# Fetching the experts' rows eight ahead instead of four, with shared semaphores, in a decoder layer on one core

## The chip, the core and the metric

The kernel runs on one core of a Trainium2 chip. A core has five engines with queues of their own: TensorE (PE, matrix products), VectorE (DVE), ScalarE (ACT), GpSimd (POOL) and SyncE (SP, which here only issues transfers). POOL issues the indirect transfers, whose rows are named by a list of indices. The metric is the device time of one execution in microseconds (us); lower is better.

## What is computed

A decoder layer on 4096 tokens (64 sequences of 64) of width 256, in float32, in three parts, each followed by `layernorm(x + part(x))`: windowed self-attention (16 heads), a latent cross-attention (16 heads), and a mixture of 16 experts. The change is in the third part. Cut to what matters, the reference of that part is:

```python
scores = sqrt(softplus(xt @ gate_w.T))
_, idx = top_k(scores + gate_b, 2)                 # two experts for each token
w = scores at idx, divided by their sum
pos = place of each token in its expert's queue    # places from CAP = 128 on are dropped
buf = zeros((16, 128, 256)).at[e, posc].add(x_pairs)
h = silu(einsum('ecd,eid->eci', buf, W1)) * einsum('ecd,eid->eci', buf, W3)    # I = 176
out = einsum('eci,edi->ecd', h, W2)
y = sum over the two choices of out[e, posc] * w
shared = (silu(xt @ Ws1.T) * (xt @ Ws3.T)) @ Ws2.T
x = layernorm(x + y + shared)
```

## The kernel before, in words

`decoder_layer` calls `local_attention`, `latent_attention` and `mixture` one after the other. In each, every engine has its own instruction list, and the lists meet in semaphores only. The change is in `mixture` (from L1497).

The mixture first routes: VectorE and GpSimd build a plan, of which `fetch_at` (which rows each expert takes, L2078) and `send_at` (where its results go, L2085) are lists of indices, one column of 128 for each expert. Meanwhile TensorE does the first 13 of 24 pieces of the shared expert's up projection (`up(q)`, L1801), one piece being 128 of its outputs for 512 tokens.

Then the 16 experts are taken in order, one expert in each iteration m of a loop that is written out on every engine:

- TensorE (L1894 to L1904): `turn_x(m+1)` transposes the rows fetched for the next expert (L1845), `expert_up(m)` makes its two hidden projections (L1854), `up(q)` does one more piece of the shared expert as long as pieces remain (11 of them, so in iterations 0 to 10), and `expert_down(m-1)` makes the output of the expert before (L1869).
- ScalarE (L1969 to L1981): `copy_x(m+1)` moves the transposed rows out of PSUM, `gate_expert(m)` does the SiLU, `copy_y(m-1)` moves the result, times its weight, into one of four slots `y_slot` (L1937). From m = 4 on `copy_y(m)` waits for `sent[m % 2]` to reach `16 * (m // 2)`: all sends of its parity up to m-2 have landed.
- VectorE multiplies the two projections (`gate_expert`, L2091).
- GpSimd (L1758 to L1779) has two kinds of indirect transfer. `fetch(e)` gathers 128 rows of `x` for expert e into `x_ex[:, e, :]`. The send of expert e waits for `y_copied`, and adds `y_slot` to the rows of `summed` in HBM. `x_ex` has a place for each of the 16 experts. The order is written out: fetches 0 to AHEAD-1, and then for each e the send of e and behind it the fetch of e + AHEAD.
- SyncE (L1658 to L1661) loads the experts' weights `packed[e]` for e = 3 to 15, 640 KB each, into a ring of 9 slots; from e = 9 on the load waits for `ex_down` of the expert that held the slot (e - 9, its down projection done). Each slot has its own semaphore `w_landed` (L1611).

When the last sends have landed, SyncE (L1662 to L1669) loads the two halves of `summed` back for eight groups of 512 tokens, three groups ahead; GpSimd adds them (`add_halves`, L1781), VectorE adds the shared expert's down projection (`down(g)` on TensorE, L1816) and takes moments, GpSimd makes the inverse deviation, ScalarE normalises, and SyncE stores.

The lines that decide who waits for a fetch are these:

```python
pe.wait_ge(ex_landed[m % AHEAD], 16 * (m // AHEAD + 1))          # L1847, turn_x(m)
pool.wait_ge(ex_landed[e % AHEAD], 16 * (e // AHEAD))            # L1760, fetch(e), e >= AHEAD
act.wait_ge(sent[m % 2], 16 * (m // 2))                          # L1941, copy_y(m), m >= SENDS
```

Of the kernel before, what the change touches and what calls it, by code (L numbers as in the profile page):

```python
# [705 lines left out]
RAWS = 4  # L706
# [4 lines left out]
def raw_weights(carried):  # L711

    return carried[:, 0:RAWS * WALL].rearrange("p (n w) -> p n w", n=RAWS)
# [783 lines left out]
def mixture(nc, x, summed, stored, packed, carried, rows_ahead, xT, logits, out):  # L1497
# [3 lines left out]
    E, CAP = 16, 128  # L1501
# [6 lines left out]
    FAR = 3.0 * TOKENS  # L1508
    LOW = -1e30
    CONSTS = 13 + E  # L1510
    AHEAD = 4
    ROUND = 4
    SECONDS = 3
    SENDS = 4
# [1 line left out]
    RING = RAWS - 1 + MORE  # L1516
    UPS = 4

    with ExitStack() as ctx:
# [3 lines left out]
        def sem(name):  # L1523
            return ctx.enter_context(nc.semaphore("m_" + name))
# [61 lines left out]
        def weights(n):  # L1586
            return raw_weights(carried)[:, n, :] if n < RAWS else more[:, n - RAWS, :]

        def w_up(n):

            return weights(n)[:, 0:W13].rearrange("p (c j i) -> p c j i", c=KC, j=3)
# [4 lines left out]
        def slot(e):  # L1596
            return 1 + e % RING

        def up_bank(g, j):
            return banks[:, (3 * g + j) % UPS, :]  # L1600

# [3 lines left out]
        def u_bank(m):  # L1605
            return banks[:, 6 + m % 2, 0:3 * P].rearrange("p (j t) -> p j t", j=3)
# [1 line left out]
        def down_bank(g, i):  # L1608
            return banks[:, 2 * (g % ROUND) + i, :]

        w_landed = [sem(f"w_landed{n}") for n in range(RING)]  # L1611
        ex_landed = [sem(f"ex_landed{n}") for n in range(AHEAD)]
        sent = [sem(f"sent{n}") for n in range(2)]
        back_in = [sem(f"back_in{n}") for n in range(SECONDS)]
        out_stored = [sem(f"out_stored{n}") for n in range(2)]
# [40 lines left out]
        @block.sync  # L1656
        def _(sp):
            for e in range(RAWS - 1, E):  # L1658
                if e >= RING:
                    sp.wait_ge(ex_down, e - RING + 1)  # L1660
                sp.dma_start(weights(slot(e)), packed[e, :, :]).then_inc(w_landed[slot(e) - 1], 16)  # L1661
            sp.wait_ge(up_filled, 3 * GROUPS)  # L1662
            for n in range(2):
                sp.wait_ge(sent[n], 16 * E // 2)
            for g in range(GROUPS):
                if g >= SECONDS:
                    sp.wait_ge(halves_added, g - SECONDS + 1)
                sp.dma_start(first[:, g, :, :], halves[0, g, :, :, :]).then_inc(back_in[g % SECONDS], 16)
                sp.dma_start(second[:, g % SECONDS, :, :], halves[1, g, :, :, :]).then_inc(back_in[g % SECONDS], 16)  # L1669
            for g in range(GROUPS):  # L1670
                sp.wait_ge(y_done, GROUP * (g + 1))
                if g >= 2:
                    sp.wait_ge(out_stored[g % 2], 16 * (g // 2))
                sp.dma_start(out_groups[g, :, :, :], y[:, g % ROUND, :, :]).then_inc(out_stored[g % 2], 16)
            for n in range(2):
                sp.wait_ge(out_stored[n], 16 * GROUPS // 2)

        @block.gpsimd
        def _(pool):
# [76 lines left out]
            pool.wait_ge(h_cleared, 2)  # L1756

            def fetch(e):  # L1758
                if e >= AHEAD:
                    pool.wait_ge(ex_landed[e % AHEAD], 16 * (e // AHEAD))  # L1760
                pool.indirect_dma_start(
                    out=x_ex[:, e, :], out_offset=None, in_=x[:, :],
                    in_offset=bass.IndirectOffsetOnAxis(ap=fetch_at[:, e:e + 1], axis=0)) \
                    .then_inc(ex_landed[e % AHEAD], 16)


            pool.wait_ge(stored, 32 * (TOKENS // UNIT))
            pool.wait_ge(targets_done, 1)
            for e in range(AHEAD):
                fetch(e)  # L1770
            pool.wait_ge(targets_done, 2)
            for e in range(E):
                pool.wait_ge(y_copied, e + 1)
                pool.indirect_dma_start(  # L1774
                    out=summed[:, :], out_offset=bass.IndirectOffsetOnAxis(ap=send_at[:, e:e + 1], axis=0),
                    in_=y_slot[:, e % SENDS, :], in_offset=None, bounds_check=2 * TOKENS - 1, oob_is_err=False,
                    compute_op=ALU.add).then_inc(sent[e % 2], 16)
                if e + AHEAD < E:
                    fetch(e + AHEAD)  # L1779
# [20 lines left out]
        def _(pe):  # L1800
            def up(q):  # L1801

                g, j = q // 3, q % 3
                if q >= UPS:

                    before_g, before_j = (q - UPS) // 3, (q - UPS) % 3
                    if before_j == 0:
                        pe.wait_ge(g_acted, 2 * before_g + 1)
                    else:
                        pe.wait_ge(h_done, 2 * before_g + before_j)  # L1810
                for c in range(KC):
                    last = pe.matmul(up_bank(g, j), w_up(0)[:, c, j, :], xT[:, c, BLOCK * g:BLOCK * (g + 1)],  # L1812
                                     start=(c == 0), stop=(c == KC - 1))
                last.then_inc(up_filled, 1)
# [29 lines left out]

            def turn_x(m):  # L1845

                pe.wait_ge(ex_landed[m % AHEAD], 16 * (m // AHEAD + 1))  # L1847
                if m >= 1:
                    pe.wait_ge(ex_copied, m)
                for c in range(KC):  # L1850
                    last = pe.transpose(x_bank[:, c * P:(c + 1) * P], x_ex[:, m, c * P:(c + 1) * P], ident[:, :])
                last.then_inc(ex_turned, 1)

            def expert_up(m):  # L1854

                pe.wait_ge(ex_copied, m + 1)
                if m >= RAWS - 1:
                    pe.wait_ge(w_landed[slot(m) - 1], 16 * (m // RING + (slot(m) >= RAWS)))
                if m >= 2:
                    pe.wait_ge(ex_gated, 2 * (m - 1))  # L1860
                else:
                    pe.wait_ge(route_act, 5)
                for j in range(3):
                    for c in range(KC):
                        last = pe.matmul(u_bank(m)[:, j, :], w_up(slot(m))[:, c, j, :], xT_ex[:, m % 2, c, :],  # L1865
                                         start=(c == 0), stop=(c == KC - 1))
                last.then_inc(ex_up, 1)
# [23 lines left out]
            for q in range(10, 13):  # L1891
                up(q)
            q = 13
            turn_x(0)  # L1894
            for m in range(E):
                if m + 1 < E:
                    turn_x(m + 1)
                expert_up(m)
                if q < 3 * GROUPS:
                    up(q)  # L1900
                    q += 1
                if m >= 1:
                    expert_down(m - 1)
# [10 lines left out]
        def _(act):  # L1914
            def gate_main(g):
                act.wait_ge(up_filled, 3 * g + 1)
                nc.scalar.activation(h_sh[:, 0, BLOCK * g:BLOCK * (g + 1)], up_bank(g, 0), ACT.Silu).then_inc(g_acted, 1)

            def gate_rest(g):
                act.wait_ge(up_filled, 3 * g + 3)  # L1920
                nc.scalar.activation(h_sh[0:64, 1, BLOCK * g:BLOCK * (g + 1)], up_bank(g, 2)[64:P, :], ACT.Silu) \
                    .then_inc(g_acted, 1)
# [209 lines left out]
def decoder_layer(nc, a, out):  # L2132

    def scratch(name, rows):
        return nc.dram_tensor(name, [rows, DIM], F32).ap()

    x1, x2 = scratch("x1", TOKENS), scratch("x2", TOKENS)
    summed = scratch("summed", 2 * TOKENS)
    packed = nc.dram_tensor("packed", [EXPERTS + 1, P, WALL], F32).ap()
    with ExitStack() as ctx:  # L2140

        carried = ctx.enter_context(nc.sbuf_tensor("carried", [P, CARRIED], F32))[:, :]
        rows_ahead = ctx.enter_context(nc.sbuf_tensor("rows_ahead", [P, GROUP * DIM], F32))[:, :]
        local_attention(nc, a["x"], a["xT"], a["attn_Wq"], a["attn_Wk"], a["attn_WvT"], a["attn_Wo"],
                        a["xattn_W_qrT"], a["xattn_W_krT"], carried, rows_ahead, x1,
                        (a["W1T"], a["W3T"], a["W2T"]), (a["Ws1T"], a["Ws3T"], a["Ws2T"]), packed)
        xT = ctx.enter_context(nc.sbuf_tensor("x2T", [P, KC, TOKENS], F32))[:, :, :]
        logits = ctx.enter_context(nc.sbuf_tensor("logits", [P, TOKENS // P, 2, EXPERTS], F32))[:, :, :, :]
        rows = ctx.enter_context(nc.sbuf_tensor("rows", [P, PAIRS, DIM], F32))[:, :, :]
        stored = ctx.enter_context(nc.semaphore("rows_stored"))  # L2150
        latent_attention(nc, x1, a["ctx"], a["rope"], a["xattn_Wq"], a["xattn_w_kc_qT"], a["xattn_w_kc_kv"],
                         a["xattn_WoT"], packed, a["gate_wT"], a["gate_b"], carried,
                         rows_ahead, xT, logits, rows, stored, x2, summed)
        mixture(nc, x2, summed, stored, packed, carried, rows_ahead, xT, logits, out)
# [45 lines left out]
```

## Time and profile before

| | us |
|---|---|
| median of 3 runs | 1587.91 |
| lowest and highest | 1587.76, 1593.17 |
| the profiled execution, its whole time | 1586.07 |
| the span of its instructions | 1584.3 |

All rows come from one profiled execution. Its span runs from the first to the last instruction; its whole time is 1.8 us more. Starts are in microseconds from the span's start. "PE" rows are matmuls, "PEld" rows the loads of their stationary operand, which overlap. A row of the timeline gives the start, the duration, engine and line, what was written from what, how many instructions are merged in it, and in brackets how long the engine sat idle before, and what ended that. "issue" is time in which the engine waited for nothing that the profile shows. A transfer's row on POOL is the time that POOL needs to issue it; it lands later. In the pages' slices each digit is a share in tenths.

### The profile page before, as it was taken

How to read it: one execution, taken by the hardware profiler on the slowest of the kernel's cores; microseconds unless marked ns; L12 is line 12 of the kernel's file. 1: busy time of each engine (PE TensorE's matmuls, PEld its weight loads, DVE VectorE, ACT ScalarE, POOL GpSimd, SP SyncE). 2: the span in 40 equal slices, each digit the busy share in tenths (PEclk: the TensorE clock that was granted, in tenths of full speed). 3: DMA queues.
4: the chain of work that ended last, by engine and by line, in shares of the span. 5: the costliest groups of instructions: out<-in, count | busy, mean ns of one | idle time of the engine just before them, and what ended most of it. 6: DMA issues, size and time to landing. Idle time of an engine off the chain costs nothing. (4 is left out here: it accounts for less than half of the span.)

```text
span 1584.3 us, 38532 instructions
## 1 busy us (share of the span) xinstructions
PE 1480.6 (93%) x15044; PEld 1407.9 (89%) x15044; DVE 929.6 (59%) x1716; ACT 799.1 (50%) x1400; POOL 378.2 (24%) x407
## 2 busy tenths in 40 slices
PE   7999999999999999999999998789999999768882
PEld 5999999999999999999999997679999999736572
DVE  4555555555555555555555546158888888772116
ACT  4565465455455456555545545145665656422314
POOL 1110110110110110110110110034444444263445
PEclk9999999999999999999999998799999999978996
DMA  6201101101101011011011013551222222322555
GB/s 212 55 1 49 37 11 48 33 14 48 29 19 48 22 26 48 13 34 48 8 40 48 0 41 84 130 132 49 73 73 73 73 73 63 117 104 60 126 135 221
DMA packets 102288, 99.62 MB, mean 63 GB/s; under 512 B 27104, under 2 KB 95456, under 8 KB 102240
## 3 DMA queue, kind: packets, MB, share of 16 engines
q1 hardware_dynamic: 99168, 94.75, 20.5%
q0 software_dynamic: 3072, 4.20, 1.7%
q8 instruction: 34, 0.56, 0.1%
q14 instruction: 14, 0.11, 0.0%
HBM read 74.46 MB, written 34.21 MB: 69 GB/s over the span
## 5 line engine op out<-in xcount | busy, mean ns | idle before, releaser
L624 DVE TENSOR_TENSOR a_mix_lo<-a_ps_mix,a_mix_hi 128x512 fp32r<-128x512 f32 x256 | 174.1, 691 | 223.5 <-ACT a_mix_hi L503 223.3
L428 PE MATMUL a_ps_qk<-a_xT_hi,a_wqk_hi 128*128 128x256 f32 x1024 | 297.6, 291 | 2.3 <-POOL a_xT_lo L298 2.2
L428 PE MATMUL a_ps_qk<-a_xT_hi,a_wqk_lo 128*128 128x256 f32 x1024 | 289.3, 283 | 0.0
L428 PE MATMUL a_ps_qk<-a_xT_lo,a_wqk_hi 128*128 128x256 f32 x1024 | 289.0, 282 | 0.0
L384 PE MATMUL a_ps_out<-a_wvo,a_mix_lo 128*128 128x256 f32 x1024 | 286.0, 279 | 0.0
L382 PE MATMUL a_ps_out<-a_wvo,a_mix_hi 128*128 128x256 f32 x1024 | 286.0, 279 | 0.0
L383 PE MATMUL a_ps_out<-a_wvo,a_mix_hi 128*128 128x256 f32 x1024 | 285.6, 279 | 0.0
L475 ACT ACTIVATE carried<-a_ps_qk 128x512 f32<-128x512 f32 x256 | 152.6, 596 | 256.2 <-PE a_ps_qk L428 254.3
L503 ACT ACTIVATE a_mix_hi<-a_ps_mix 128x512 fp32r<-128x512 f32 x256 | 148.5, 593 | 175.7 <-PE a_ps_mix L368 174.9
L306 POOL TENSOR_TENSOR a_x_hl<-carried,a_x_hl 64x1024 fp32r<-64x1024 f32 x32 | 77.2, 2412 | 535.4 <-ACT a_x_hl L517 535.3
L428 PEld LDWEIGHTS a_ps_qk<-a_xT_hi,a_wqk_hi 128*128 128x128 f32 x1024 | 195.4, 191 | 4.9 <-issue 2.6
L428 PEld LDWEIGHTS a_ps_qk<-a_xT_lo,a_wqk_hi 128*128 128x128 f32 x1024 | 195.6, 191 | 0.0
L428 PEld LDWEIGHTS a_ps_qk<-a_xT_hi,a_wqk_lo 128*128 128x128 f32 x1024 | 195.5, 191 | 0.0
L383 PEld LDWEIGHTS a_ps_out<-a_wvo,a_mix_hi 128*128 128x128 f32 x1024 | 193.2, 189 | 0.0
L384 PEld LDWEIGHTS a_ps_out<-a_wvo,a_mix_lo 128*128 128x128 f32 x1024 | 192.8, 188 | 0.0
L382 PEld LDWEIGHTS a_ps_out<-a_wvo,a_mix_hi 128*128 128x128 f32 x1024 | 192.6, 188 | 0.0
L367 PE MATMUL a_ps_mix<-a_pT_hi,a_x_hl 128*128 128x256 f32 x512 | 139.4, 294 | 1.9 <-DVE a_mix_lo L624 1.2
L368 PE MATMUL a_ps_mix<-a_pT_lo,a_x_hl 128*128 128x256 f32 x512 | 133.0, 283 | 0.0
L592 DVE TENSOR_TENSOR a_s_sb<-a_ps_s,a_mask 128x512 f32<-128x512 f32 x64 | 44.0, 688 | 127.0 <-PE a_ps_s L337 126.8
L367 PEld LDWEIGHTS a_ps_mix<-a_pT_hi,a_x_hl 128*128 128x128 f32 x512 | 97.4, 190 | 12.8 <-issue 7.8
L616 DVE TENSOR_TENSOR a_pT_lo<-a_ps_s,a_pT_hi 64x512 fp32r<-64x512 f32 x128 | 87.8, 686 | 26.4 <-ACT a_pT_hi L489 24.5
L990 POOL TENSOR_TENSOR l_s_sb<-l_s_sb,l_inv_sum 128x512 f32<-128x512 f32 x64 | 68.0, 1084 | 132.0 <-DVE l_inv_sum L1386 132.0
(251 smaller groups left out, 3217.0 us busy)
## 6 DMA issues: line engine op xcount, KB each, us to landing
carried<-x SPq DMA_DIRECT2D x32, 256.0 KB, 4.2
m_more<-packed SPq DMA_DIRECT2D x10, 640.0 KB, 4.8
carried<-packed SPq DMA_DIRECT2D x7, 640.0 KB, 4.5
a_xT_raw<-xT SPq DMA_DIRECT2D x16, 256.0 KB, 2.8
a_y_and_res<-x SPq DMA_DIRECT2D x16, 256.0 KB, 2.8
x<-a_y_and_res SPq DMA_DIRECT2D x16, 256.0 KB, 2.2
l_x_nat<-x SPq DMA_DIRECT2D x16, 256.0 KB, 2.9
l_x_res<-x SPq DMA_DIRECT2D x16, 256.0 KB, 3.2
```

What stands on the lines that cost most here:

```text
L306: pool.tensor_tensor(x_hl[rows, 1 - e, :, :], x_raw[rows, :, :], x_hl[rows, e, :, :].bitcast(F32), ALU.subtract).then_inc(x_lo_done, 1)
L367: pe.matmul(dst, x_hl[:, e, 2 * p + b, cols], pT_hi[:, e, p, b, :, :], start=True, stop=False)
L368: last = pe.matmul(dst, x_hl[:, e, 2 * p + b, cols], pT_lo[:, e, p, b, :, :], start=False, stop=True)
L382: pe.matmul(ps_out[:, p, 0, :], mix_hi[:, j % RING, hp, :], wvo[:, k, 0, :], start=start, stop=False)
L383: pe.matmul(ps_out[:, p, 0, :], mix_hi[:, j % RING, hp, :], wvo[:, k, 1, :], start=False, stop=False)
L384: last = pe.matmul(ps_out[:, p, 0, :], mix_lo[:, j % RING, hp, :], wvo[:, k, 0, :], start=False, stop=stop)
L428: last = pe.matmul(dst, w, v[:, c, :], start=(n == 0), stop=(n == 3 * KC - 1))
L475: nc.scalar.activation(qk[:, hh, :, :], ps_qk[:, hh % 2, :, :], ACT.Copy).then_inc(qk_copied, 1)
L503: nc.scalar.activation(mix_hi[:, j % RING, :, :].rearrange("d h (b q) -> d h b q", b=2), src, ACT.Copy).then_inc(mix_hi_done, 1)
L616: dve.tensor_tensor(pT_lo[rows, e, p, :, :, :], src, pT_hi[rows, e, p, :, :, :].bitcast(F32), ALU.subtract).then_inc(pT_lo_done, 1)
L624: dve.tensor_tensor(lo, src, hi, ALU.subtract).then_inc(mix_lo_done, 1)
L990: pool.tensor_tensor(s_sb[:, half, p, :, :], s_sb[:, half, p, :, :], inv_sum[:, half, p, :].unsqueeze(2).to_broadcast([P, HS, SEQ]), ALU.m ...
```

## The change

`AHEAD` goes from 4 to 8, so that fetches 0 to 7 stand ahead of the first send, and then the fetch of e + 8 stands behind the send of e. Two fetches (2n and 2n+1) share one of four semaphores `ex_landed`; `turn_x(m)` waits for both fetches of its pair, and `fetch(e)` for e of 8 and more waits until the pair four pairs before has landed. The weights of three experts in a row share one of three semaphores `w_landed`; `expert_up(m)` waits for all loaded weights of its three (m = 9 for those of 9, 10 and 11; m = 12 for 12, 13 and 14). The loads of the weights, their slots and what each load waits for stay.

```diff
--- before.py
+++ after.py
@@ -1508,7 +1508,7 @@
     FAR = 3.0 * TOKENS
     LOW = -1e30
     CONSTS = 13 + E
-    AHEAD = 4
+    AHEAD = 8
     ROUND = 4
     SECONDS = 3
     SENDS = 4
@@ -1596,6 +1596,10 @@
         def slot(e):
             return 1 + e % RING
 
+        def weights_count(e):
+
+            return 16 * sum(1 for n in range(RAWS - 1, E) if n // 3 % 3 == e // 3 % 3 and n // 3 <= e // 3)
+
         def up_bank(g, j):
             return banks[:, (3 * g + j) % UPS, :]
 
@@ -1608,8 +1612,8 @@
         def down_bank(g, i):
             return banks[:, 2 * (g % ROUND) + i, :]
 
-        w_landed = [sem(f"w_landed{n}") for n in range(RING)]
-        ex_landed = [sem(f"ex_landed{n}") for n in range(AHEAD)]
+        w_landed = [sem(f"w_landed{n}") for n in range(3)]
+        ex_landed = [sem(f"ex_landed{n}") for n in range(AHEAD // 2)]
         sent = [sem(f"sent{n}") for n in range(2)]
         back_in = [sem(f"back_in{n}") for n in range(SECONDS)]
         out_stored = [sem(f"out_stored{n}") for n in range(2)]
@@ -1658,7 +1662,7 @@
             for e in range(RAWS - 1, E):
                 if e >= RING:
                     sp.wait_ge(ex_down, e - RING + 1)
-                sp.dma_start(weights(slot(e)), packed[e, :, :]).then_inc(w_landed[slot(e) - 1], 16)
+                sp.dma_start(weights(slot(e)), packed[e, :, :]).then_inc(w_landed[e // 3 % 3], 16)
             sp.wait_ge(up_filled, 3 * GROUPS)
             for n in range(2):
                 sp.wait_ge(sent[n], 16 * E // 2)
@@ -1756,12 +1760,14 @@
             pool.wait_ge(h_cleared, 2)
 
             def fetch(e):
+
+                n = e // 2
                 if e >= AHEAD:
-                    pool.wait_ge(ex_landed[e % AHEAD], 16 * (e // AHEAD))
+                    pool.wait_ge(ex_landed[n % 4], 32 * (n // 4))
                 pool.indirect_dma_start(
                     out=x_ex[:, e, :], out_offset=None, in_=x[:, :],
                     in_offset=bass.IndirectOffsetOnAxis(ap=fetch_at[:, e:e + 1], axis=0)) \
-                    .then_inc(ex_landed[e % AHEAD], 16)
+                    .then_inc(ex_landed[n % 4], 16)
 
 
             pool.wait_ge(stored, 32 * (TOKENS // UNIT))
@@ -1844,7 +1850,7 @@
 
             def turn_x(m):
 
-                pe.wait_ge(ex_landed[m % AHEAD], 16 * (m // AHEAD + 1))
+                pe.wait_ge(ex_landed[m // 2 % 4], 32 * (m // AHEAD + 1))
                 if m >= 1:
                     pe.wait_ge(ex_copied, m)
                 for c in range(KC):
@@ -1855,7 +1861,7 @@
 
                 pe.wait_ge(ex_copied, m + 1)
                 if m >= RAWS - 1:
-                    pe.wait_ge(w_landed[slot(m) - 1], 16 * (m // RING + (slot(m) >= RAWS)))
+                    pe.wait_ge(w_landed[m // 3 % 3], weights_count(m))
                 if m >= 2:
                     pe.wait_ge(ex_gated, 2 * (m - 1))
                 else:
```

## Rows read from the trace of the kernel before

**Rows 1.** The page: span, busy time by engine, and one line of its DMA issues.

```profile
span 1584.3 us, 38532 instructions
...
PE 1480.6 (93%) x15044; PEld 1407.9 (89%) x15044; DVE 929.6 (59%) x1716; ACT 799.1 (50%) x1400; POOL 378.2 (24%) x407
...
m_more<-packed SPq DMA_DIRECT2D x10, 640.0 KB, 4.8
```

**Rows 2.** Who waited for whom, 1446 to 1530 us: total, times, longest.

```profile
PEld m_banks L1851 <- DMA m_routing<-x,m_fetch_at: 21.0, 11, 3.8
...
PE m_banks L1851 <- DMA m_routing<-x,m_fetch_at: 16.5, 9, 3.4
...
ACT m_y_slot L1942 <- DMA summed<-m_y_slot,m_send_at: 2.6, 1, 2.6
```

**Rows 3.** Timeline of PE, ACT and POOL, iterations 1 and 2, and the first fetches.

```profile
1442.26 0.97 POOL L1761 DMA_INDIRECT m_routing<-x,m_fetch_at  x1 [0.30 <-issue]
...
1444.78 0.94 POOL L1761 DMA_INDIRECT m_routing<-x,m_fetch_at  x1 [0.30 <-issue]
...
1446.07 0.38 PE L1851 MATMUL m_banks<-m_ident,m_routing 128*128 128x128 f32 x2
...
1450.59 0.38 PE L1851 MATMUL m_banks<-m_ident,m_routing 128*128 128x128 f32 x2
...
1454.73 0.38 PE L1851 MATMUL m_banks<-m_ident,m_routing 128*128 128x128 f32 x2
...
1454.93 0.47 ACT L1942 ACTIVATE m_y_slot<-m_banks,m_w_slot 128x256 f32<-128x256 f32 x1 [0.27 <-PE m_banks L1877]
...
1456.33 1.63 POOL L1774 DMA_INDIRECT summed<-m_y_slot,m_send_at  x1 [10.61 <-ACT m_y_slot L1942]
...
1458.26 1.00 POOL L1761 DMA_INDIRECT m_routing<-x,m_fetch_at  x1 [0.30 <-issue]
1459.07 0.47 ACT L1942 ACTIVATE m_y_slot<-m_banks,m_w_slot 128x256 f32<-128x256 f32 x1 [0.27 <-PE m_banks L1877]
1460.38 1.59 POOL L1774 DMA_INDIRECT summed<-m_y_slot,m_send_at  x1 [1.12 <-ACT m_y_slot L1942]
```

**Rows 4.** Timeline of PE, iteration 3 and the start of iteration 4.

```profile
1462.46 0.44 PE L1851 MATMUL m_banks<-m_ident,m_routing 128*128 128x128 f32 x2 [3.42 <-DMA m_routing<-x,m_fetch_at]
...
1468.33 0.38 PE L1851 MATMUL m_banks<-m_ident,m_routing 128*128 128x128 f32 x2
```

**Rows 5.** Stretches: length; busy PE, PEld, DVE, ACT, POOL; PE clock, DMA share, GB per s.

```profile
1458.00:1463.00 5.00, 1.58 (x10) 1.12 (x9) 0.00 (x0) 1.14 (x3) 3.32 (x3) 1.00 0.82 198
1463.00:1468.00 5.00, 5.00 (x19) 3.30 (x18) 0.74 (x3) 0.86 (x3) 0.26 (x1) 0.66 0.23 47
...
1506.00:1522.00 16.00, 10.02 (x71) 8.62 (x72) 1.44 (x6) 4.88 (x14) 9.32 (x7) 1.00 0.36 56
```

**Rows 6.** Timeline of the last experts.

```profile
1519.91 0.44 PE L1851 MATMUL m_banks<-m_ident,m_routing 128*128 128x128 f32 x2 [1.82 <-DMA m_routing<-x,m_fetch_at]
...
1522.39 1.50 PE L1865 MATMUL m_banks<-m_xT_ex,m_more 128*128 128x128 f32 x12
...
1522.59 0.47 ACT L1942 ACTIVATE m_y_slot<-m_banks,m_w_slot 128x256 f32<-128x256 f32 x1 [0.29 <-PE m_banks L1877]
...
1523.89 1.57 POOL L1774 DMA_INDIRECT summed<-m_y_slot,m_send_at  x1 [2.88 <-ACT m_y_slot L1942]
...
1526.04 1.55 POOL L1774 DMA_INDIRECT summed<-m_y_slot,m_send_at  x1 [0.58 <-issue]
...
1527.82 0.47 ACT L1942 ACTIVATE m_y_slot<-m_banks,m_w_slot 128x256 f32<-128x256 f32 x1 [2.55 <-DMA summed<-m_y_slot,m_send_at]
1529.07 1.55 POOL L1774 DMA_INDIRECT summed<-m_y_slot,m_send_at  x1 [1.47 <-ACT m_y_slot L1942]
```

**Rows 7.** The view of line 1774 (sends): from issue to landing.

```profile
DMA to landing us min/median/max: 3.8/3.9/4.7
```

**Rows 8.** The view of line 1761 (fetches): from issue to landing.

```profile
DMA to landing us min/median/max: 2.7/2.8/4.2
```

## The prediction

> **What bounds the kernel now.** The page says that the span is 1584.3 us, and that PE is busy for 93% of it [rows 1]; that is an average, and the change touches only the experts' stretch near the end. So I read next who waited for whom from 1446 to 1530 us. The reader is to see that TensorE waits there for fetches, in its weight loads 11 times for 21.0 us and in its matmuls 9 times for 16.5 us (the two overlap, so they aren't added), and that ScalarE waits once, 2.6 us, for a send [rows 2]. The timeline then gives the rhythm. Where TensorE isn't held up, iterations 1 and 2 start at 1450.59 and 1454.73: **4.14 us an expert** with its piece of the shared expert. Iteration 3 should start at 1454.73 + 4.14 = 1458.87; its transpose runs at 1462.46 after 3.42 us of waiting for fetch 4, and iteration 4 starts 5.87 us after that [rows 3, 4].
>
> Fetch 4 is late because it stands on POOL behind the send of expert 0: that send needs the copy of 1454.93, starts at 1456.33, and fetch 4 at 1458.26 [rows 3]. This closes a loop: copy e, send e, fetch e+4, transpose e+4 in iteration e+3, whose last work is the down projection of e+2, and copy e+2. So two experts go round in one send issue, one fetch to landing (2.7 to 4.2 us [rows 8]) and one iteration. Copy 1 starts at 1459.07 and copy 15 at 1527.82 [rows 3, 6]: 68.75 us for 14 experts, 4.91 each.
>
> **What the change removes.** With eight ahead, fetch e+8 hangs on copy e, and its transpose belongs to the iteration that ends in the down projection of e+6. The loop has six experts in it, not two. Fetch 9 (the later of the pair 8, 9) takes the place of fetch 5, behind send 1 of 1460.38: issued at 1460.38 + 1.59 + 0.30 = 1462.27, landed by 1466.5 at the 4.2 of rows 8. Iteration 7, which wants it, starts at 1454.73 + 5 x 4.14 = 1475.43. Fetch 15, the last, follows send 7: copy 7 starts at 1454.93 + 7 x 4.14 = 1483.91, its send 1.31 to 1.40 later, the fetch 1.89 after that, landed by 1491.4; iteration 13 wants it at about 1496.8. Both have 5 us or more in hand, so no fetch is waited for.
>
> **What it adds.** Four more fetches stand ahead of send 0. A fetch takes (1444.78 - 1442.26) / 2 = 1.26 us of POOL in a row of them, so fetches 4 to 7 run from 1446.0 to 1451.1; send 0 can't start before 1456.33 anyway [rows 3]. Cost 0, with 5 us of cover. The pair wait makes `turn_x(0)` (1446.07) wait for fetch 1, issued at 1442.26 and landed at 1445.1 by the median of 2.8: cost 0, or 0.4 with the longest landing, 4.2 [rows 3, 8]. Later pairs have the 5 us above. In `fetch(e)` the wait for pair (e-8) is for rows that TensorE has long transposed. The number of fetches, sends and loads is as before, and the queue of SyncE is unchanged; past the wait nothing new is queued.
>
> The weights' shared waits: load 11 needs the down projection of 2, which ends iteration 3, at 1463.0 in the new rhythm, and takes 4.8 us [rows 1]; iteration 9 wants it at 1483.7. Load 14 starts after down 5 (1475.4) and lands by 1480.2; iteration 12 wants it at 1494.4. Cost 0, with over 13 us of cover.
>
> **What is late next.** In iterations 0 to 10 it is TensorE. Iteration 11 would start at 1454.73 + 9 x 4.14 = 1491.99, and copy 9, which comes 0.20 behind the start of an iteration as copy 0 does [rows 3], at 1492.19. POOL keeps up: send 1.59, gap 0.30, fetch 0.99, and 0.58 ahead of a send that is ready [rows 3, 6] are 3.46 us, under 4.14. Copy m also waits for the landing of send m-2, given two iterations, 8.28 us, less the 1.31 to 1.40 from copy to send: it has 6.9 us, and the longest landing was 4.7 [rows 7].
>
> Iterations 11 to 15 have no shared piece. TensorE needs 1522.39 - 1519.91 = 2.48 us for one [rows 6]; what ends last is the send. From copy 13 to its send are 1.30 us, from that to copy 15 3.93 (landing and wake): **5.23 us for two experts**, 2.62 each [rows 6]. Copies 11, 13 and 15 hang on copy 9 through three such turns: 1492.19 + 3 x 5.23 = 1507.88. The even ones (10 at 1494.7, then 12 and 14) end at 1505.1, in time for the last down projection, about 1.1 us. POOL's sends, 2.15 us apart where two followed closely [rows 6], have room.
>
> **The sum.** The last copy moves from 1527.82 to 1507.88: **-19.9 us**. What follows (send 15, the reload, the adds, the moments, the stores) hangs on the last send, takes its 1584.3 - 1529.07 = 55.2 us as before, and moves with it; the shared expert's down projection on TensorE starts behind the last expert and moves by as much. The profiled execution would go from 1586.07 to 1566.1. The median shown is 1587.91, 1.8 above it; I take the sum off the median: **1568.0 us**.
>
> Bounds: if sends weren't waited for, TensorE would set copy 15 at 1492.19 + 6 x 2.48 = 1507.1, 0.8 less; an offset of the medians may be 2 us either way. If sends land in 4.7 at the end too, three turns cost 3 x 0.8 = 2.4 more; one slow iteration (5.87 for 4.14) costs 1.7; the pair wait 0.4. That is 1565 to 1573, and the sum stays inside.
>
> **The rivals.**
>
> *A. The sends land later.* More fetches in flight share the transfer engines with the sends and the weights, and the stretch is a quarter shorter. For it: the DMA share was 0.82 from 1458 to 1463 us, when weights, fetches and sends met [rows 5]. Against: no landing was over 4.7 [rows 7], the seven weight loads behind `ex_down` are done by 1485, and the turns that count come after 1492. If landings grew to 6 us, iterations up to 10 would still hide them (6.9), and three turns would cost 3 x 2.1 = 6.3 us: 1574. Chance 0.09.
>
> The Trainium skill bears on this: DMA: Bandwidth & Descriptors, section SWDGE vs HWDGE vs iDMA, says that only one software queue is allocated, so that a send would stand in its rings behind every fetch issued before it. By this rule A is what eight ahead gives at the start; no run shows yet what an eight-deep queue does. Apart from that rule, the rows say that fetch 7 is issued at 1449.8 and lands by 1454.0, ahead of send 0, and from then on each send has one fetch ahead of it as now.
>
> *B. TensorE's clock falls.* From 1463 to 1468 us, after the wait of 3.42, the granted clock was 0.66 (partly at 1.2 GHz), and that iteration took 5.87. Against: with less idle time, iterations 1 and 2 ran in 4.14, and the end without shared pieces had 1.00 from 1506 to 1522, in spite of waits of 1.8 us [rows 4, 5, 6]. Were all iterations from 3 to 10 slow, 8 x 1.73 = 13.8 us come back, and some 2 more of the last five: 1584. Chance 0.03.
>
> *C. It doesn't do what it says.* If another wait of POOL or TensorE keeps the fetches where they are (the pair before, a three of weights that lands late), the time stays at 1588 give or take 3. The margins above speak against it. Chance 0.04.
>
> *D. Slower.* `copy_y(m)` on ScalarE waits for send m-2, and behind it there stand the copy of the next rows and the gate. A turn of two experts is the landing plus 5.23 - 3.84 = 1.39 us, the landing being 3.84 within rows 7's 3.8 to 3.9. Over the 7 turns from copy 1 to copy 15 it equals the present 68.75 us when a landing takes 68.75 / 7 - 1.39 = 8.4 us; from there on the kernel is slower. At 10 us the stretch is 7 x 11.39 = 79.7, +11: 1599. For: nothing but the engines' share of 0.82. Against: twice the longest landing seen. Chance 0.03.
>
> **How the numbers follow.** Forecast 0.81, A 0.09, B 0.03, C 0.04, D 0.03. About 0.5% (8 us) is what a measurement of this kernel can tell from no change. Faster by more: the forecast and A, 0.90, and of B and C 0.01. Within: 0.06. Slower: D, 0.03. The range takes the bounds and most of A: 1563 to 1575.
>
> **What would show it.** No wait of L1851 for a fetch but a fraction of a microsecond at the first; iterations 1 to 10 at 4.14; the last five copies about 2.6 apart with ScalarE waiting for sends some three to five times; the last send at 1509; the tail 55 us long. It is wrong if landings of line 1774 reach 6 us, if the granted clock is under 0.9 between 1460 and 1508, if POOL's sends stand behind fetches, or if a weights wait appears at L1865 in iteration 9 or 12.

## The result, and the profile after

| | before | after |
|---|---|---|
| median, us | 1588.69 (4 runs) | 1571.55 (4 runs) |
| lowest and highest | 1587.76, 1593.17 | 1567.32, 1577.12 |
| the profiled execution | 1586.07 | 1577.12 |
| its span | 1584.3 | 1575.3 |

The ratio after to before is 0.9879, 95% interval 0.9853 to 0.9906: 1588.69 x 0.0121 = 19.2 us faster, or 1.2%. A second timing gave 0.9887 (0.9866 to 0.9909). The two profiled executions differ by 9.0 us only; the traces show what the other 10 us are.

The view of who waited for whom, 1446 to 1530 us, changed kernel (total, times, longest), in the rows that answer to [rows 2]:

```profile
POOL summed L1780 <- ACT m_y_slot L1948: 25.6, 14, 6.5
...
ACT m_y_slot L1948 <- PE m_banks L1883: 8.2, 11, 2.0
ACT m_y_slot L1948 <- DMA summed<-m_y_slot,m_send_at: 7.5, 5, 4.0
...
PE m_banks L1857 <- ACT m_xT_ex L1934: 0.8, 1, 0.8
```

No row of L1857 (the transpose, L1851 before) waits for a fetch any more; 21.0 and 16.5 us stood there. ScalarE's wait for sends has grown from 2.6 us once to 7.5 us in five, the longest 4.0: this is what is late next.

The timeline of the changed kernel, TensorE's transposes and ScalarE's copies out (the answer to [rows 3, 4, 6]):

```profile
1459.75 0.38 PE L1857 MATMUL m_banks<-m_ident,m_routing 128*128 128x128 f32 x2
...
1463.89 0.38 PE L1857 MATMUL m_banks<-m_ident,m_routing 128*128 128x128 f32 x2
...
1464.10 0.47 ACT L1948 ACTIVATE m_y_slot<-m_banks,m_w_slot 128x256 f32<-128x256 f32 x1 [0.27 <-PE m_banks L1883]
...
1468.04 0.38 PE L1857 MATMUL m_banks<-m_ident,m_routing 128*128 128x128 f32 x2
...
1468.24 0.47 ACT L1948 ACTIVATE m_y_slot<-m_banks,m_w_slot 128x256 f32<-128x256 f32 x1 [0.27 <-PE m_banks L1883]
...
1501.16 0.38 PE L1857 MATMUL m_banks<-m_ident,m_routing 128*128 128x128 f32 x2
...
1501.36 0.47 ACT L1948 ACTIVATE m_y_slot<-m_banks,m_w_slot 128x256 f32<-128x256 f32 x1 [0.27 <-PE m_banks L1883]
...
1503.79 0.47 ACT L1948 ACTIVATE m_y_slot<-m_banks,m_w_slot 128x256 f32<-128x256 f32 x1 [0.29 <-PE m_banks L1883]
...
1506.81 0.47 ACT L1948 ACTIVATE m_y_slot<-m_banks,m_w_slot 128x256 f32<-128x256 f32 x1 [0.89 <-DMA summed<-m_y_slot,m_send_at]
...
1508.89 0.47 ACT L1948 ACTIVATE m_y_slot<-m_banks,m_w_slot 128x256 f32<-128x256 f32 x1 [0.54 <-DMA summed<-m_y_slot,m_send_at]
...
1511.87 0.47 ACT L1948 ACTIVATE m_y_slot<-m_banks,m_w_slot 128x256 f32<-128x256 f32 x1 [1.10 <-DMA summed<-m_y_slot,m_send_at]
```

Iterations start at 1459.75, 1463.89, 1468.04 and so on to 1501.16: ten steps of 4.14, where iteration 3 before took 5.87 [rows 4]. Copies 0 to 9 are 4.14 apart (1464.10 to 1501.36). From there the last six come at 2.43, 3.02, 2.08, 2.98, 2.05 and, the last, 4.50. From copy 0 to copy 15 are 1518.42 - 1464.10 = **54.3 us** against 1527.82 - 1454.93 = **72.9** before: -18.6.

The end of that stretch on POOL and SyncE:

```profile
1513.12 1.55 POOL L1780 DMA_INDIRECT summed<-m_y_slot,m_send_at  x1 [1.43 <-ACT m_y_slot L1948]
...
1513.92 0.47 ACT L1948 ACTIVATE m_y_slot<-m_banks,m_w_slot 128x256 f32<-128x256 f32 x1 [0.95 <-DMA summed<-m_y_slot,m_send_at]
...
1515.17 1.55 POOL L1780 DMA_INDIRECT summed<-m_y_slot,m_send_at  x1 [0.50 <-issue]
...
1518.42 0.47 ACT L1948 ACTIVATE m_y_slot<-m_banks,m_w_slot 128x256 f32<-128x256 f32 x1 [4.02 <-DMA summed<-m_y_slot,m_send_at]
1519.67 1.55 POOL L1780 DMA_INDIRECT summed<-m_y_slot,m_send_at  x1 [2.94 <-ACT m_y_slot L1948]
```

Send 13 goes out at 1513.12, and copy 15 starts at 1518.42 when it has landed, 5.30 us later; the same step took 3.93 before [rows 6]. The trace has 5.2 us from the issue of send 13 to its landing, and 3.7 or 3.8 for sends 10, 11, 12, 14 and 15 around it. From the last send at 1519.67 to the span's end are 55.6 us, 55.2 before.

The landings, in the views of the sends' line and of the fetches' line, which answer to [rows 7, 8]:

```profile
DMA to landing us min/median/max: 3.7/3.9/5.4
```

```profile
DMA to landing us min/median/max: 2.7/2.8/5.8
```

Medians stay at 3.9 and 2.8, while the longest have grown from 4.7 to 5.4 and from 4.2 to 5.8. The stretches of the changed kernel (columns as in [rows 5]):

```profile
1350.00:1378.00 28.00, 24.51 (x296) 23.90 (x296) 23.29 (x49) 13.87 (x25) 9.37 (x11) 0.88 0.17 53
...
1430.00:1446.00 16.00, 15.72 (x62) 13.66 (x62) 5.24 (x4) 0.60 (x1) 7.42 (x7) 0.50 0.00 1
1446.00:1456.00 10.00, 9.61 (x22) 4.79 (x21) 2.32 (x8) 1.39 (x4) 5.46 (x6) 0.67 0.19 55
1464.00:1502.00 38.00, 38.00 (x207) 28.02 (x206) 8.98 (x25) 15.92 (x44) 22.26 (x17) 1.00 0.74 180
```

The experts' shared part ran at a granted clock of 1.00 with a DMA share of 0.74. But ahead of the experts, where nothing changed, the clock was 0.88, then 0.50 and 0.67, and copy 0 came at 1464.10 instead of 1454.93: 9.2 us late. The first fetch was late already, at 1449.01 instead of 1440.74. So -18.6 in the stretch, +9.2 ahead of it and +0.4 behind make the -9.0 of the two spans. Whether those 9.2 us belong to the change had to be settled by a second profile of each kernel.

### The profile page after: what moved, and what is told of

Read it like the earlier page. It is cut to its first block and busy times, and to the rows that moved or that the text cites. A ratio compares the mean times of both kernels' runs of the same rounds, so it can differ in the third digit from the quotient of the medians.

```text
span 1575.3 us, 38532 instructions
## 1 busy us (share of the span) xinstructions
PE 1485.2 (94%) x15044; PEld 1414.8 (90%) x15044; DVE 929.5 (59%) x1716; ACT 798.8 (51%) x1400; POOL 378.3 (24%) x407
```

## The experiments

The theory is this: the fetches were late by their place in POOL's order, and the loop from a copy to a fetch and back holds AHEAD - 2 experts; once it is slack, TensorE sets 4.14 us an expert, and in the last five the landing of sends does. In every trace I read the start of copy 0, the stretch from copy 0 to copy 15, and the tail from the last send to the span's end.

| run | copy 0 | stretch | tail | span |
|---|---|---|---|---|
| before | 1454.93 | 72.9 | 55.2 | 1584.3 |
| before, second profile | 1455.30 | 74.5 | 55.2 | 1586.3 |
| after | 1464.10 | 54.3 | 55.6 | 1575.3 |
| after, second profile | 1454.55 | 54.5 | 54.5 | 1564.8 |
| fetch part alone | 1461.09 | 54.7 | 55.6 | 1572.6 |
| weights' part alone | 1463.01 | 74.9 | 56.3 | 1595.4 |
| 3 ahead | 1456.27 | 161.8 | 56.0 | 1675.3 |
| 5 ahead | 1460.77 | 54.5 | 55.3 | 1571.8 |
| 6 ahead | 1456.56 | 53.2 | 57.2 | 1568.2 |
| 8 ahead, own semaphores | 1460.50 | 54.7 | 55.9 | 1572.3 |
| 16 ahead | 1455.38 | 52.8 | 55.5 | 1565.0 |
| 4 send semaphores | 1454.32 | 50.9 | 56.9 | 1563.5 |
| the same, stores between loads | 1456.07 | 50.9 | 50.1 | 1558.4 |
| the same again | 1463.07 | 50.9 | 50.1 | 1565.4 |

**Both kernels again.** No edit.

> The kernel before, profiled a second time. Copy 0 started at 1454.93 in its first profile and at 1464.10 in that of the changed kernel. Theory (that start wanders from execution to execution, by TensorE's clock ahead of the experts, whatever the kernel): here it lies anywhere from 1454 to 1464, and the stretch from copy 0 to copy 15 is 71 to 76 us. Rival (the change makes the routing later): the kernel before stays within 1 us of 1454.9.

> The changed kernel again, timed in five rounds. Theory: copy 0 between 1454 and 1464, the stretch 53 to 56 us, ratio to the kernel before 0.985 to 0.990 (18.6 us in 1588 is 0.988). Rival (the later copy 0 belongs to the change): copy 0 at 1462 or later again, ratio 0.993 or above.

Measured: copy 0 at 1455.30 in the kernel before, at 1454.55 in the changed one. The first of these is what its rival expected (within 1 us of 1454.9), so no trace of the kernel before has a late start; it is the changed kernel's own early start that shows that the change does not bring one with it. With nearly equal starts the spans are 1586.3 and 1564.8 (1584.3 in the first profile of the kernel before, so 19.5 to 21.5 us less), and the stretch went from 74.5 to 54.5. The ratio over five rounds was 0.9887. The stretches of the changed kernel's second profile, ahead of the experts:

```profile
1350.00:1378.00 28.00, 24.26 (x258) 23.43 (x258) 22.16 (x44) 14.35 (x27) 7.55 (x8) 1.00 0.24 77
...
1430.00:1446.00 16.00, 16.00 (x57) 9.74 (x56) 4.51 (x10) 1.53 (x4) 6.57 (x6) 0.71 0.08 25
1446.00:1456.00 10.00, 9.17 (x56) 7.03 (x56) 2.33 (x6) 3.96 (x11) 3.47 (x5) 1.00 0.27 70
```

Set against the first profile, in the same stretches of time, the clock is 1.00 where it was 0.88, 0.71 where it was 0.50, and 1.00 where it was 0.67. The instructions in them are the same code, but in the late execution displaced by the lateness itself. It had begun ahead of the mixture: the last L1417 of the latent attention, which no edit touches, ran at 1381.55 in the early execution and at 1386.88 in the late one. The fetch part alone, the weights' part alone, five ahead, eight with own semaphores and the last run of the table started copy 0 at 1460.5 to 1463.1 too; the others at 1454.3 to 1456.6. Starts this far apart would account for most of the spread of unprofiled executions, 1588.2 to 1596.6 in 11 runs of the kernel before on one chip; that it is the same cause there is not shown.

**The two parts by themselves.** The fetch part alone keeps the nine weight semaphores:

```diff
-        w_landed = [sem(f"w_landed{n}") for n in range(3)]
+        w_landed = [sem(f"w_landed{n}") for n in range(RING)]
-                sp.dma_start(weights(slot(e)), packed[e, :, :]).then_inc(w_landed[e // 3 % 3], 16)
+                sp.dma_start(weights(slot(e)), packed[e, :, :]).then_inc(w_landed[slot(e) - 1], 16)
-                    pe.wait_ge(w_landed[m // 3 % 3], weights_count(m))
+                    pe.wait_ge(w_landed[slot(m) - 1], 16 * (m // RING + (slot(m) >= RAWS)))
```

> The change's fetch part alone (eight ahead, two to a semaphore; the weights keep their nine semaphores). The stretch from copy 0 to copy 15 was 72.9 us before and 54.3 after. Theory (the fetch loop is all of it): 53 to 56 us, total as the whole change, 1566 to 1574. Rival (the shared weight semaphores give or take something): the stretch differs from 54.3 by over 2 us, and a wait of L1865's counterpart for a weight load shows in one of the two kernels.

The weights' part alone is the changed kernel with `AHEAD = 4` and one semaphore to a fetch:

```diff
-    AHEAD = 8
+    AHEAD = 4
-        ex_landed = [sem(f"ex_landed{n}") for n in range(AHEAD // 2)]
+        ex_landed = [sem(f"ex_landed{n}") for n in range(AHEAD)]
-                    pool.wait_ge(ex_landed[n % 4], 32 * (n // 4))
+                    pool.wait_ge(ex_landed[e % AHEAD], 16 * (e // AHEAD))
-                    .then_inc(ex_landed[n % 4], 16)
+                    .then_inc(ex_landed[e % AHEAD], 16)
-                pe.wait_ge(ex_landed[m // 2 % 4], 32 * (m // AHEAD + 1))
+                pe.wait_ge(ex_landed[m % AHEAD], 16 * (m // AHEAD + 1))
```

> The change's weight part alone (four fetches ahead, one semaphore each; three weights to a semaphore). Theory: the stretch stays at 72 to 74 us and the total at 1586 to 1593, as before. Rival (the weights' part carries some of the gain or of its shortfall): over 2 us off in the stretch.

Measured: the fetch part has a stretch of 54.7 and a ratio of 0.9896 (0.9854 to 0.9938), 1574.78 in the median, 0.8 above the total expected; the weights' part has a stretch of 74.9, 0.9 over the range expected, and a ratio of 1.0005 (0.9979 to 1.0031). The second profile of the kernel before has 74.5. So the fetches carry the gain, and the shared weight semaphores cost nothing that shows.

**How far ahead.** The same edit with `AHEAD = 3`, `5` and `6`:

> Three fetches ahead. Theory (a loop of AHEAD minus 2 experts, 10.5 us round with a shared piece and 8.7 without, as the chain of before shows): copy e+1 hangs on copy e, so 9 x 10.5 + 4 x 8.7 + 2 x 2.6 = 134 us from copy 0 to copy 15, total about 1650. Rival (each fetch ahead gives its linear share of 18.6 / 4 = 4.6 us): 77.5 us in the stretch, total about 1593.

> Five fetches ahead, one semaphore each. Theory: three experts share a round of 10.5 us, 3.5 each, under TensorE's 4.14, and 2.9 each in the last five against 2.6: the stretch is 54 to 57 us, so nearly all of the gain is there with one more fetch ahead, total 1567 to 1576. Rival (linear share): 68 us in the stretch, total about 1584.

> Six fetches ahead, one semaphore each. Theory: four experts to a round of 10.5 us is 2.6 each, under TensorE's 4.14 and level with the sends' 2.6 at the end: the stretch from copy 0 to copy 15 is 53 to 55.5 us, as with eight. Rival (linear share of the 18.6 us): 63.6 us.

Five ahead gave 54.5 and six 53.2, both in the theory's range; a linear share would have been 68 and 63.6. So one more fetch ahead than before already gives all of it, as a round of 10.5 us over three experts is under 4.14 each. Five is at the edge: its trace still has three weight loads that wait for a fetch, 1.7 us the longest, where six and eight have none. In exchange ScalarE waits less for sends there, 3.2 us instead of 7.5.

Three ahead gave 161.8, where the theory said 134 and the linear rival 77.5. The direction and kind are the theory's (13 waits for fetches), the size is not. One round, in the timeline of that kernel:

```profile
1507.29 0.47 ACT L1947 ACTIVATE m_y_slot<-m_banks,m_w_slot 128x256 f32<-128x256 f32 x1 [0.27 <-PE m_banks L1882]
1508.60 1.59 POOL L1779 DMA_INDIRECT summed<-m_y_slot,m_send_at  x1 [10.30 <-ACT m_y_slot L1947]
1510.49 0.99 POOL L1766 DMA_INDIRECT m_routing<-x,m_fetch_at  x1 [0.30 <-issue]
...
1513.36 0.69 PE L1856 MATMUL m_banks<-m_ident,m_routing 128*128 128x128 f32 x2 [6.11 <-DMA m_routing<-x,m_fetch_at]
...
1513.84 2.77 PE L1870 MATMUL m_banks<-m_xT_ex,m_more 128*128 128x128 f32 x12
...
1520.70 0.47 ACT L1947 ACTIVATE m_y_slot<-m_banks,m_w_slot 128x256 f32<-128x256 f32 x1 [3.48 <-PE m_banks L1882]
```

```profile
1500.00:1540.00 40.00, 21.58 (x73) 15.58 (x74) 2.81 (x8) 5.81 (x15) 7.74 (x6) 0.71 0.27 69
```

From copy 4 of 1507.29 to copy 5 at 1520.70 are 13.41 us. Copy to send 1.31, send to fetch 1.89, fetch to transpose 2.87 are as in the chain before; but from the transpose to the copy it takes 7.34 us, where an iteration has 4.34 (4.14 + 0.20) in the changed kernel. The granted clock is 0.71 over the window of 40 us, and 0.50 (1.2 GHz) from 1513.30 to 1516.00, right after the 6.11 us of waiting: the twelve matmuls of the hidden projections took 2.77 us there, and 1.50 in the changed kernel at 1.00. With the shared piece behind them (3.40 us instead of 1.88) and the transposes this is the 3.0 us. The step that failed in this expectation is that I priced the round with TensorE at its full rate: here a wait cost its own length and the slower clock behind it.

**Sixteen ahead.** All fetches stand ahead of send 0, two to a semaphore (8 of them).

```diff
-    AHEAD = 8
+    AHEAD = 16
-                    .then_inc(ex_landed[n % 4], 16)
+                    .then_inc(ex_landed[n], 16)
-                pe.wait_ge(ex_landed[m // 2 % 4], 32 * (m // AHEAD + 1))
+                pe.wait_ge(ex_landed[m // 2], 32)
```

> All 16 fetches ahead of the first send, two to a semaphore. The burst takes 16 x 1.26 = 20.2 us of POOL, so send 0 starts some 5 us after its copy instead of 1.3. Theory (a late send is hidden while copy m waits only for send m-2, and TensorE sets the pace): POOL catches up at about 2.2 us a send, the stretch is 53 to 56 us, landings of sends stay under 5.5. Rival A (a deep queue delays the sends behind it): sends land in 6 us or more and the stretch grows over 57.

The timeline of POOL in that kernel:

```profile
1441.21 1.21 POOL L1767 DMA_INDIRECT m_routing<-x,m_fetch_at  x1 [8.26 <-DVE m_w_slot L2093]
...
1460.27 0.95 POOL L1767 DMA_INDIRECT m_routing<-x,m_fetch_at  x1 [0.30 <-ACT m_y_slot L1948]
1461.53 1.63 POOL L1780 DMA_INDIRECT summed<-m_y_slot,m_send_at  x1 [0.30 <-issue]
1463.46 1.57 POOL L1780 DMA_INDIRECT summed<-m_y_slot,m_send_at  x1 [0.30 <-issue]
1465.34 1.56 POOL L1780 DMA_INDIRECT summed<-m_y_slot,m_send_at  x1 [0.30 <-issue]
1469.06 1.56 POOL L1780 DMA_INDIRECT summed<-m_y_slot,m_send_at  x1 [2.15 <-ACT m_y_slot L1948]
```

The burst ends at 1461.2, and send 0 starts at 1461.53, 6.2 us after its copy of 1455.38; sends 1 and 2 follow 1.9 us apart, and then POOL waits for copies again. The stretch was 52.8, 0.2 below the range expected. The landings, in the view of the sends' line:

```profile
DMA to landing us min/median/max: 3.8/3.9/5.9
```

A send landed in 3.9 us in the median, as with eight ahead, and in 5.9 at the most, over the 5.5 expected and under rival A's 6. The prediction's rival A drew on the Trainium skill, DMA: Bandwidth & Descriptors, section SWDGE vs HWDGE vs iDMA, which has one software queue allocated; from that the prediction argued that a send would stand behind the fetches. With 16 ahead the three sends right behind the burst landed in 4.5, 5.9 and 4.7 us, and none of it reached the path. With eight ahead send 0 landed in 3.9, the median. That the burst caused even those 2 us is not shown: a send in the middle of the loop took 7.1 us in the trace of four send semaphores, where one fetch went out ahead of each.

**The pair wait.** Eight ahead with eight semaphores of their own.

> Eight ahead with eight semaphores, one to a fetch. Theory (the pair wait costs nothing): the transposes of iterations 0 and 1 come as close together as in the changed kernel (1.22 us from the first to the second), no wait for a fetch in either, stretch 53 to 55.5 us. Rival (the pair wait costs at the start or delays fetches on POOL): the stretch or the time from the first fetch to copy 0 (15.1 us in the changed kernel) is shorter by 0.5 us or more.

The transposes of experts 0 and 1 were 1.22 us apart (1451.64 and 1452.86), no fetch was waited for, and from the first fetch to copy 0 were 15.15 us (15.09 in the changed kernel); the stretch was 54.7. Executions with an early start have 14.19 from the first fetch to copy 0, in the kernel before and in the changed one alike. Sharing costs nothing that shows.

**What is late next: the sends.**

```diff
-        sent = [sem(f"sent{n}") for n in range(2)]
+        sent = [sem(f"sent{n}") for n in range(SENDS)]
-            for n in range(2):
-                sp.wait_ge(sent[n], 16 * E // 2)
+            for n in range(SENDS):
+                sp.wait_ge(sent[n], 16 * E // SENDS)
-                    compute_op=ALU.add).then_inc(sent[e % 2], 16)
+                    compute_op=ALU.add).then_inc(sent[e % SENDS], 16)
-                    act.wait_ge(sent[m % 2], 16 * (m // 2))
+                    act.wait_ge(sent[m % SENDS], 16 * (m // SENDS))
```

> The changed kernel with four semaphores for sends, so that copy m waits for send m-4 (its slot's last user) instead of m-2. Theory (the last five experts are set by the landing of sends, one of which took 5.2 us): ScalarE waits for no send, the last copies come 2.1 to 2.5 apart, the stretch falls from 54.3 to 51.5 to 53, total 1 to 3 us under the changed kernel. Rival (POOL's issue of sends or TensorE sets the end anyway): the stretch stays at 54.

The stretch fell to 50.9, 0.6 below the range expected, and no copy waits for a send. The ratio to the kernel before was 0.9847 (0.9811 to 0.9884), median 1566.64. The last copies and sends:

```profile
1496.44 0.47 ACT L1948 ACTIVATE m_y_slot<-m_banks,m_w_slot 128x256 f32<-128x256 f32 x1 [0.29 <-PE m_banks L1883]
...
1498.86 0.47 ACT L1948 ACTIVATE m_y_slot<-m_banks,m_w_slot 128x256 f32<-128x256 f32 x1 [0.29 <-PE m_banks L1883]
...
1501.29 0.47 ACT L1948 ACTIVATE m_y_slot<-m_banks,m_w_slot 128x256 f32<-128x256 f32 x1 [0.29 <-PE m_banks L1883]
...
1503.49 0.47 ACT L1948 ACTIVATE m_y_slot<-m_banks,m_w_slot 128x256 f32<-128x256 f32 x1 [0.29 <-PE m_banks L1883]
...
1504.74 1.55 POOL L1780 DMA_INDIRECT summed<-m_y_slot,m_send_at  x1 [0.65 <-issue]
...
1505.25 0.47 ACT L1948 ACTIVATE m_y_slot<-m_banks,m_w_slot 128x256 f32<-128x256 f32 x1 [1.28 <-PE m_banks L1883]
1506.60 1.55 POOL L1780 DMA_INDIRECT summed<-m_y_slot,m_send_at  x1 [0.30 <-issue]
```

Copies are 2.43 and 2.42 apart, TensorE's own pace; the last two hang on the down projections alone, and POOL issues send 15 0.30 us after send 14. The longest landing of a send was 7.1 us in this trace, and no one waited for it.

Not all of the shorter stretch reaches the end. Set against the changed kernel's second profile, which starts within 0.3 us of this one, the stretch is 3.6 us shorter and the tail 2.4 longer (56.9 instead of 54.5), and the span only 1.3 shorter. VectorE's wait for a store in the tail is 9.4 us here and 6.9 there. The interval of the ratio overlaps that of the changed kernel, so the timing does not tell the two apart either.

**Behind the experts: the stores.**

```diff
+            def store(g):
+                sp.wait_ge(y_done, GROUP * (g + 1))
+                if g >= 2:
+                    sp.wait_ge(out_stored[g % 2], 16 * (g // 2))
+                sp.dma_start(out_groups[g, :, :, :], y[:, g % ROUND, :, :]).then_inc(out_stored[g % 2], 16)
             for g in range(GROUPS):
...
                 sp.dma_start(second[:, g % SECONDS, :, :], halves[1, g, :, :, :]).then_inc(back_in[g % SECONDS], 16)
+                if g >= 5:
+                    store(g - 5)
-            for g in range(GROUPS):
-                sp.wait_ge(y_done, GROUP * (g + 1))
-                if g >= 2:
-                    sp.wait_ge(out_stored[g % 2], 16 * (g // 2))
-                sp.dma_start(out_groups[g, :, :, :], y[:, g % ROUND, :, :]).then_inc(out_stored[g % 2], 16)
+            for g in range(GROUPS - 5, GROUPS):
+                store(g)
```

> As the run with four send semaphores, and SyncE's stores of groups 0 to 2 stand behind the loads of groups 5 to 7 instead of all stores behind all loads. Theory (VectorE waits 7.5 us at group 4 for the store of group 0, which stands behind the last load): that wait goes, the tail from the last send shrinks from 55.5 to 48 to 50 us, total 6 to 10 us under the changed kernel. Rival (a store between loads delays the loads by as much): the tail stays at 54 or more, with add_halves waiting for loads.

> Four send semaphores and the stores of groups 0 to 2 between the loads, timed in five rounds. From the first profiles: stretch 50.9 instead of 54.3 and tail 50.1 instead of 55.6, so 8 to 10 us under the changed kernel on the same chip, ratio to the kernel before 0.979 to 0.984.

In the changed kernel VectorE sits idle at group 4 for the store of group 0:

```profile
1535.96 2.08 ACT L1993 ACTIVATE m_routing<-m_routing,m_shift,m_rstd 128x256 f32<-128x256 f32 x4 [17.07 <-POOL m_shift L1801]
...
1547.23 8.54 SPq L1678 DMA_DIRECT2D out<-m_routing  x4
...
1554.20 1.29 DVE L2119 TENSOR_TENSOR m_routing<-m_banks,x2T 128x512 f32<-128x512 f32 x2 [7.88 <-DMA out<-m_routing]
```

ScalarE had the rows of group 0 ready at 1535.96 + 2.08 = 1538.04, but the first store goes out at 1547.23, behind the last load, and VectorE waits for it until 1554.20. With the stores between, the views of the line of VectorE's add say who held it up, first in the changed kernel, then in this one:

```profile
  DMA out<-m_routing: 7.9, 1
```

```profile
  DMA out<-m_routing: 3.3, 3
```

The wait for stores fell from 7.9 us to 3.3 in three, and the tail from 55.6 to 50.1. That is 5.5 us, with the tail just above the 48 to 50 expected. Against the run that differs in the stores alone, four send semaphores, the wait fell from 9.4 and the tail from 56.9: 6.8 us, and the span from 1563.5 to 1558.4 in spite of a start 1.8 us later. The first timing gave 0.9835 (0.9807 to 0.9862), which four runs don't tell from the 0.9847 above; the second, over five rounds, 0.9806 (0.9778 to 0.9834), median 1562.77 beside 1574.28 of the changed kernel on the same chip: 11.5 us less where 8 to 10 were expected, and 0.9806 against 0.9887, intervals that do not overlap. This version beats both kernels.

## Why the prediction was right, and where it missed

- **The bound and the loop: right.** The two-expert loop over POOL's order was what held the experts' stretch. The sweep over the depth and the two parts by themselves show it: the wait of TensorE for fetches is gone, and the fetch part alone has the whole gain.
- **What the change adds: right at nothing.** Four more fetches of 1.25 us lay in POOL's idle time (sends began 6.5 us after the burst), and neither the pair wait nor the weights' three showed.
- **Iterations 0 to 10 at 4.14: right**, to the hundredth, at a granted clock of 1.00 (rival B did not happen there).
- **The last five experts: the mechanism right, the size off.** The step "copies 11, 13 and 15 hang on copy 9 through three such turns: 1492.19 + 3 x 5.23" gives 15.7 us; measured were 1518.42 - 1501.36 = 17.1. The three turns took 5.45, 5.06 and 6.55. The third has the late landing of send 13, 5.3 us to the next copy instead of 3.93. It came in all four traces with eight ahead and two send semaphores (last gap 4.50 to 4.68 us), and in none with 5, 6 or 16 ahead (2.38 to 2.82). Four of four makes chance unlikely, but why that send lands late is open: send 11 (1508.06) had a send 2.08 us behind it too, and copy 13 followed it in 3.81. The stretch was mis-sized by 1.4 us: 19.9 predicted, 18.6 measured.
- **The tail at 55.2: right** within a microsecond (55.6 and 54.5).
- **The sum against the medians: 1568.0 for 1571.55.** The gain was 19.2 by ratio, close to the 19.9 of the sum. Of the 3.5 us between the medians, 1.4 are the stretch above and 0.8 the median of the kernel before, which moved from 1587.91 to 1588.69; the rest lies in the step "an offset of the medians may be 2 us either way". Copy 0 starts 9 us apart in executions of one kernel, so that a median of four runs can move by several microseconds, and that bound was too small: the median of the second timing was 1574.28, at the edge of the range, with 1594.99 for the kernel before beside it. One of the first four runs, 1577.12, lay outside it, so that the first median fell inside owes something to luck in the starts.
- **Rival A** came true in small: the longest landings did grow (to 5.4 for sends, 5.8 for fetches). In iterations 0 to 10 that stayed under the 6.9 us that they hide; in the last five one landing of 5.2 us counted in full, and is the 1.4 us above, not the 6.3 of the rival. C (the fetches stay where they are) and D (slower) did not happen.

## What to carry to other kernels

When one in-order queue issues both the inputs of later work and the outputs of present work, count how many units of work the loop through it holds, divide its round by that number, and compare with the pace of the engine that should be the bound: prefetch need only go as deep as makes the quotient smaller, and here five were as good as eight. Deeper cost nothing here: with eight the burst lay in idle time, and with 16 it held up the first sends, but nothing waited for them. Then look at once at the next wait with the same test: a semaphore shared by parity made a four-slot buffer wait for the send two back, and giving each slot its own was worth 3.4 us of the stretch. Then follow what is won to the end of the span: in the one pair of traces with nearly equal starts only 1.3 us of it arrived there.

## What the runs showed of the hardware

- TensorE's granted clock ahead of the experts went two ways in the same code: 1.00, 0.71 and 1.00 in three stretches of one execution, 0.88, 0.50 and 0.67 in the same stretches of time in another, 9.5 us apart at copy 0. What decides between them is open; the kernel's own order alone doesn't, since the changed kernel showed both.
- A wait can cost more than its length, where TensorE's clock falls behind it: with three ahead, 6.1 us of waiting in one round were followed by a granted clock of 0.50 and 3.0 us of slower work.
- An indirect fetch of 128 rows of 1 KB lands 2.8 us after its issue in the median, with 4, 8 or 16 issued ahead. The Trainium skill, DMA: Bandwidth & Descriptors, section Anatomy of one DMA — SWDGE (gpsimd) path, has about 2.0 us plus the bytes over 436 GB/s, which is an estimate of 2.3 us; the trace has half a microsecond more, and it decides.
